# Attention by tiles of 416 and 256 tokens with one unit for the halo, instead of three tiles of 256 tokens

## The edit

The 672 tokens that are needed are computed in two tiles: tile A of 416 tokens (the halo's 160 and the first 256 of the core's own) and tile B of 256. Queries and recurrence input are computed for 288 tokens of tile A. The 32 halo queries of all 16 heads are one unit: `q` is set apart by GpSimd so that a head group's 4 heads by 32 queries fill the 128 rows. There is one plan, with 17 units in the order of blocks 1, 0, 2, 3, 4. The weights' rounding is cut into pieces, placed behind items, and VectorE now does the rest part of `w_out` too. The second tile of `x` is loaded at the start, on ScalarE's queue.

```diff
+    HALO = WIN + WARM
+    WIDE = HALO + TT
+    PAD = 2 * TT - WIDE
+    XPW_A = WARM + TT
-    UNITS = BLK * DC
+    UNITS = 1 + OB * DC
...
-        MID = [["v1_", "x1T0", "x1T1"], [], ["xp0", "xT0"], ["xp1", "xT1"], ["cT0"], ["cT1"], ["k0"], ["k1"],
-               ["oT0", "q0"], [], ["q1"], ["out0"], ["oT1", "v0", "out1"]]
-        FIRST = [["xT0", "xT1"], ["cT0"], ["cT1"], ["k0"], ["k1"], ["q0"], [], ["q1"], ["oT1", "v0", "out1"]]
-        ENDING = [["v1_", "x1T0", "x1T1"], [], ["xp0"], [], [], ["xp1"], [], [],
-                  ["oT0"], ["out0"], ["x1T0_"], [], ["oT1", "out1"], ["x1T1_"], ["xp0_", "xp1_"]]
-        BEFORE = [["xT0", "xT1"], ["cT0", "cT1"], ["k0", "k1"], ["q0", "q1"], ["v0", "v1"]]
+        BEFORE = [["xTA0", "xTA1", "xTA2", "xTA3"], ["cTA0", "cTA1", "cTA2", "cTA3"], ["kA0", "kA1", "kA2", "kA3"],
+                  ["qA0", "qA1", "qA2", "qA3"], ["v1"]]
+        MAIN = [["v2"], ["v0"], ["v3"], ["xTB0", "xTB1"], ["cTB0"], ["cTB1"], ["kB0"], ["qB0"], ["oT1", "kB1", "out1"],
+                ["oT0", "qB1"], ["out0"], ["x1T1", "v4"], ["x1T0"], ["oT2", "v5"], ["out2"], ["x1T2"], ["xpA0"],
+                ["oT3", "xpA1"], ["out3"], ["x1T3"], ["xpA2"], ["oT4", "xpA3", "out4"], ["x1T4", "xpB0", "xpB1"]]
+        BLOCK_ORDER = (1, 0, 2, 3, 4)
+        UNIT_LIST = [(j, w) for j in BLOCK_ORDER for w in (range(DC) if j > 0 else (0,))]
...
-            sp.dma_start(x_nat[0][:, :, :], x_tiles[0]).then_inc(x_in[0], 16)
+            sp.dma_start(x_nat[0][:, 1, :], x_tiles[0][:, 1, :]).then_inc(x_in[0], 16)
+            sp.dma_start(x_nat[0][P - WARM:P, 0, :], x_tiles[0][P - WARM:P, 0, :]).then_inc(x_in[0], 16)
...
+            act.dma_start(x_nat[1][:, :, :], x_tiles[1]).then_inc(x_in[1], 16)
...
+            for x in range(2):
+                nc.gpsimd.tensor_tensor(
+                    q_apart[x][:, :, :].rearrange("p r (g q) -> p r g q", g=DC),
+                    qT[x][:, :, 0:WARM].bitcast(F32).unsqueeze(2).to_broadcast([P, DC, DC, WARM]),
+                    q_mask[:, :].rearrange("p (g q) -> p g q", g=DC).unsqueeze(1).to_broadcast([P, DC, DC, WARM]),
+                    ALU.mult).then_inc(q_set_apart, 1)
...
+            def scores(U):
+                j, w = UNIT_LIST[U]
+
+                pe.wait_ge(exp_done, CREDIT + U - 1)
+                if j == 0:
+
+                    pe.wait_ge(q_set_apart, 2)
+                    for r in range(DC):
+                        last = three(scores_of(U)[0][:, r, PAD:2 * P], [t[:, r, :] for t in q_apart],
+                                     [t[:, r, PAD:2 * P] for t in kT], True, True)
+                    last.then_inc(scores_done, 1)
+                    return
...
+            for s, row in enumerate(rows):
+                for lag, stage in ((0, scores), (LAG_T, turn_probs), (LAG_V, probs_v)):
+                    if 0 <= s - lag < UNITS:
+                        stage(s - lag)
+                for item in row:
+                    if item.kind != "oT":
+                        emit(item)
```

More of the change, by code:

```diff
@@ L35 @@
 SPLIT = ("xT", "x1T", "cT", "q", "k", "oT")
+SOON = ("xT", "x1T", "xp")
 SBUF_FROM, SBUF_TO = 16512, 229344
@@ L43, in __init__ @@
         self.name, self.use, self.split = name, None, None
-        self.kind, self.w = name.rstrip("_")[:-1], int(name.rstrip("_")[-1])
+        self.kind, self.w = name.rstrip("0123456789"), int(name[-1])
+        self.wide = self.kind[-1] == "A"
+        if self.kind[-1] in "AB":
+            self.kind = self.kind[:-1]
 class Plan:
[L50 to L54, removed]
+    def __init__(self, slots):
+        self.slots, self.items, use, split = [[Item(name) for name in names] for names in slots], {}, 0, 0
+        for row in self.slots:
+            kinds = [0 if item.kind == "oT" else 1 if item.kind in SOON else 2 for item in row]
+            assert kinds == sorted(kinds)
             for item in row:
-                self.items[item.name], item.slot = item, s
+                self.items[item.name] = item
                 if item.kind != "oT":
@@ L60, in __init__, with __getitem__ @@
                     item.split, split = split, split + 1
[L61 to L73, removed]
+    def __getitem__(self, name):
+        return self.items[name]
 def block_kernel(nc, xseq, cond, firsts, signs, w_cond, w_qkv, w_out, w_x, w_h, b_h, w1, b1, w2, b2, out):
@@ L209, in block_kernel @@
     own_pred, a = put("own_pred", [P, P], a, I8)
+    halo_pred, a = put("halo_pred", [P, P], a, I8)
+    q_mask, a = put("q_mask", [P, P], a)
     small = {}
@@ new lines, in block_kernel, with emptied @@
+        BLOCK_ORDER = (1, 0, 2, 3, 4)
+        UNIT_LIST = [(j, w) for j in BLOCK_ORDER for w in (range(DC) if j > 0 else (0,))]
+        plan = Plan(BEFORE + MAIN)
+        before_rows, rows = plan.slots[:len(BEFORE)], plan.slots[len(BEFORE):]
+        assert len(rows) >= SLOTS and len(UNIT_LIST) == UNITS
+        W_QKV_READ = plan["v5"]
+        assert all(item.use <= W_QKV_READ.use for item in plan.items.values() if item.kind in ("cT", "k", "q", "v"))
+        TURNS = ("xT", "x1T")
+        def emptied(eng, name):
+            use = plan[name].use
+            eng.wait_ge(work_empty[use % 2], 1 + use // 2 + 1)
@@ new lines, in block_of, with units_through, turn_of, queries @@
+        def block_of(U):
+            return UNIT_LIST[U][0]
+        def units_through(j):
+            return 1 + max(U for U in range(UNITS) if block_of(U) == j)
+        def turn_of(j):
+            return BLOCK_ORDER.index(j)
+        def queries(j):
+            return slice(0, WARM) if j == 0 else slice(WARM, WARM + P) if j % 2 else slice(WARM + P, WARM + 2 * P)
+        def x1T_of(j):
+            tokens = queries(j)
+            return [t[:, :, tokens] for t in x1T_A] if j < 3 else \
+                [t[:, :, tokens.start - WARM:tokens.stop - WARM] for t in x1T_B]
@@ L403, in heads_of, with scores_of, place_of @@
             return [(2 * a + h % 2, 2 * b + h // 2) for h in range(GH)]
[L405 to L410, removed]
+        def scores_of(U):
+            all_s = score_bank[U % 2].rearrange("p b (h k) -> p (b h) k", h=2)
             first, second = all_s[:, :, 0:P], all_s[:, :, P:2 * P]
-            return (all_s, second, first) if par == 0 and u < DC else (all_s, first, second)
+            return (all_s, second, first) if block_of(U) == 3 else (all_s, first, second)
+        def place_of(item, part):
+            name, w, bank = item.kind, item.w, work_bank[item.use % 2]
+            if name == "x1T":
+                src = bank.rearrange("p (c t) -> p c t", c=DC)
+                return x1T_of(w)[part], src[:, :, P - WARM:P] if w == 0 else src
+            if name == "k" and item.wide:
+                return kT[part][:, w, PAD:PAD + WIDE], bank[:, 0:WIDE]
+            if name == "k":
+                return kT[part][:, 2 * w:2 * w + 2, 0:TT], bank.rearrange("p (c t) -> p c t", c=2)
+            if item.wide:
+                return qT[part][:, w, :], bank[:, 0:XPW_A]
+            return qT[part][:, 2 * w:2 * w + 2, WARM:XPW_A], bank.rearrange("p (c t) -> p c t", c=2)
         W2_AHEAD, W2_LO_AHEAD = 4, 2
@@ L458, in _ @@
             sp.dma_start(first_in[:, :], firsts).then_inc(flags_in, 16)
-            for n in range(1, NT):
+            for n in range(2, NT):
                 sp.dma_start(x_nat[n][:, :, :], x_tiles[n]).then_inc(x_in[n], 16)
@@ L611, in emit @@
                     for j in range(2):
-                        last = nc.scalar.activation(xT[0][:, 2 * w + j, :], bank[:, j * TT:(j + 1) * TT], ACT.Copy,
-                                                    scale=ys[:, 2 * w + j:2 * w + j + 1])
+                        last = nc.scalar.activation(dst[0][:, 2 * w + j, 0:TT], bank[:, j * TT:(j + 1) * TT], ACT.Copy,
+                                                    scale=factor[:, 2 * w + j:2 * w + j + 1])
                     last.then_inc(split_hi, 1)
[L615 to L621, removed]
-                    nc.scalar.activation(dst, src, ACT.Copy).then_inc(split_hi, 1)
[L623 to L630, removed]
@@ L658, in _ @@
             act.wait_ge(ys_set, 1)
-            for i, row in enumerate(before.slots):
+            for i, row in enumerate(before_rows):
                 if i == 1:
@@ new lines, in _ @@
+            for s, row in enumerate(rows):
+                for item in row:
+                    if item.kind == "oT" or item.kind in SOON:
+                        emit(item)
+                if s < UNITS:
+                    U = s
+                    act.wait_ge(max_ready, U + 1)
+                    act.wait_ge(turn_done, CREDIT + U + 1 - 4)
+                    if U == 0:
+                        act.wait_ge(w_lo, BY_VECTOR)
+                    for r in range(GH):
+                        last = nc.scalar.activation(
+                            probs[U % 4][:, r, :], scores_of(U)[1][:, r, :], ACT.Exp,
+                            bias=neg_max[:, U % 4, r:r + 1], scale=SCALE, accum_out=row_sum[:, U % 4, r:r + 1])
```

(183 more changed lines are left out.)

376 lines of the change are left out of this document (164 added, 212 removed).

## What the kernel has to compute

```python
def reference(x, cond, w_cond, w_qkv, w_out, Wx, Wh, b, W1, b1, W2, b2):
    ys = cond / sqrt(512)                                    # modulated product
    d = rsqrt((ys * ys) @ (w_cond * w_cond) + 1e-8)
    c = ((x * ys[:, None, :]) @ w_cond) * d[:, None, :]
    q, k, v = heads(c @ w_qkv)                               # 16 heads of 32
    # a query in a block of 128 sees the 128 keys up to itself: own block and the block before
    x = x + merge(softmax(band(q @ k.T / sqrt(32))) @ v) @ w_out
    xp = x @ Wx + b                                          # recurrence over the tokens
    h_t = tanh(xp_t + h_(t-1) @ Wh)
    return x + (relu(h @ W1 + b1) @ W2 + b2)                 # feed-forward
```

## The kernel as it stood

| | us |
|---|---|
| median of 3 runs | 433.4 (430.98 to 433.47) |
| the profiled execution | 433.54 |
| its span on the slowest core (core 6) | 431.7 |
| spans of the 8 cores | 422.9 to 431.7 |

### One profiled run, no edit

The page is one execution under the profiler, slowest core; times in us unless marked ns, Lnnn a source line. Parts: engine busy times, 40 slices in busy tenths (PEclk is TensorE's granted clock), DMA queues, the critical chain, the costliest instruction groups (busy, mean ns, idle before and its releaser), DMA issues.

```text
span 431.7 us, 7602 instructions; the slowest of 8 cores (422.9 to 431.7 us)
## 1 busy us (share of the span) xinstructions
PE 401.4 (93%) x2970; PEld 356.8 (83%) x2970; DVE 256.8 (59%) x748; ACT 185.4 (43%) x576; POOL 47.7 (11%) x43
## 2 busy tenths in 40 slices
PE   2999899999998988779999999999999999999993
PEld 2698788788876975579999999999999888888872
DVE  2754554587643574425888888888888862233321
ACT  4455522275313553125566555655666522222120
POOL 4204510032100225000000000000000140000000
PEclk9999999999999995888999999999999999999998
DMA  6963000000001930006500000000000100000002
GB/s 181 309 138 106 3 2 2 0 2 2 2 2 36 323 131 0 2 0 202 192 0 2 2 0 2 2 0 2 2 1 2 26 0 0 2 0 2 0 1 103
DMA packets 11466, 19.19 MB, mean 44 GB/s; under 512 B 3936, under 2 KB 3936, under 8 KB 10912
## 3 DMA queue, kind: packets, MB, share of 16 engines
q1 hardware_dynamic: 10816, 18.38, 13.7%
q0 software_dynamic: 80, 0.26, 0.4%
q10 hardware_dynamic: 528, 0.00, 0.1%
HBM read 17.59 MB, written 1.05 MB: 43 GB/s over the span
## 4 chain that ended last, share of the span: by engine, by line
PE 85%; DVE 5%; ACT 4%; issue 2%; DMA 2%; POOL 0%; SPq 0%; DVEq 0%; ACTq 0%
PE ps L1361 23%; PE ps L1170 13%; PE ps L1172 12%; PE ps L1171 12%; PE ps L1366 8%; PE ps L1285 2%; PE ps L1295 2%; PE ps L1312 2%; ACT probs L702 2%; DMA stage_probs<-w_cond 2%; PE ps L1264 2%; PE ps L1234 2%; PE ps L1235 1%; PE ps L1348 1%; PE ps L1238 1%
## 5 line engine op out<-in xcount | busy, mean ns | idle before, releaser
L1361 PE MATMUL ps<-states,w_h_hi 128*128 128x276 f32 (+1 forms) x560 | 136.1, 339 | 1.6 <-DVE states L982 1.6
L1366 PE MATMUL ps<-states,w_h_lo 128*128 128x138 f32 (+1 forms) x526 | 119.9, 228 | 0.0
L1361 PEld LDWEIGHTS ps<-states,w_h_hi 128*128 128x128 f32 x560 | 103.9, 190 | 2.0 <-issue 1.3
L1366 PEld LDWEIGHTS ps<-states,w_h_lo 128*128 128x128 f32 x526 | 101.7, 193 | 0.0
L725 ACT ACTIVATE states<-pre 128x138 fp32r<-128x138 f32 (+1 forms) x140 | 44.7, 319 | 56.8 <-DVE pre L975 49.6
L982 DVE TENSOR_TENSOR states<-pre,states 128x138 fp32r<-128x138 f32 (+1 forms) x144 | 42.9, 298 | 10.9 <-ACT pre L728 10.4
L969 DVE TENSOR_TENSOR pre<-ps,xp 128x138 f32<-128x138 f32 (+1 forms) x140 | 38.7, 297 | 12.4 <-PE ps L1366 12.2
L743 ACT ACTIVATE hid_tmp<-ps,b_T 128x512 f32<-128x512 f32 x16 | 18.8, 1176 | 57.4 <-PE ps L1172 57.4
L728 ACT ACTIVATE pre<-pre 128x138 f32<-128x138 f32 (+1 forms) x140 | 42.2, 302 | 0.0
L975 DVE TENSOR_TENSOR pre<-pre,ps 128x138 f32<-128x138 f32 (+1 forms) x140 | 40.9, 292 | 1.2
L702 ACT ACTIVATE probs<-ps,neg_max 128x128 f32<-128x128 f32 x80 | 28.3, 372 | 29.1 <-DVE neg_max L914 29.0
(11 more groups left out here) (167 smaller groups left out, 803.9 us busy)
## 6 DMA issues: line engine op xcount, KB each, us to landing
w_raw<-w SPq DMA_DIRECT2D x8, 1024.0 KB, 13.4
x_nat<-xseq SPq DMA_DIRECT2D x3, 512.0 KB, 10.5
stage_probs<-w_cond SPq DMA_DIRECT2D x4, 256.0 KB, 7.4
stage_own<-w_qkv SPq DMA_DIRECT2D x1, 1024.0 KB, 9.7
stage_q<-w_qkv SPq DMA_DIRECT2D x1, 1024.0 KB, 11.8
stage_v<-w_qkv SPq DMA_DIRECT2D x1, 1024.0 KB, 14.0
stage_probs<-w_out SPq DMA_DIRECT2D x8, 128.0 KB, 4.1
stage_own<-w_x SPq DMA_DIRECT2D x1, 1024.0 KB, 7.1
```

The source lines that it names most:

```text
L1361: nc.tensor.matmul(sums[m][:, :, cols], w_h_hi[:, k, m * P:(m + 1) * P], now[:, k, :, cols], start=(taken[m] == 0 and not lo_was_first), s ...
L1366: last = nc.tensor.matmul(sums[m][:, 0, cols], w_h_lo_sb[:, k, m * P:(m + 1) * P], now[:, k, 0, cols], start=False, stop=(taken[m] == DC))
```

## Forecast, written ahead of the run

TensorE was taken to set the pace up to the recurrence. 433.4 less 21 (15 projections, 6 units) less 10 (order) plus 1.5 (start) gave about 403 us, range 391 to 416.

## Measured

Run time went down by 8.1%.

The changed kernel takes 397.7 us where the kernel before takes 432.9 (430.98 to 433.47): the ratio is 0.9195, with a 95% interval of 0.9158 to 0.9233, some 35 us. In three of its four timed executions cores of one or both dies show a lower mean granted clock (0.91 instead of 0.98) and it took 412 to 413 us; the comparison leaves these out, and 397.7 is the time of the fourth, which is the profiled one (two further executions took 397.7 and 397.9). Spans of the cores: 392.9 to 396.0 us.

The account below looks back on a forecast made before the run.

Parts of the forecast that it names:

- TensorE sets the pace up to the recurrence: Up to the recurrence, near 196 us: TensorE is busy 14 of 15 us in most stretches and bounds the time.
- 15 us for the projections: Condition, k, q and recurrence input: 576 matmuls of 256 columns (69 us) become 54 us of wider and 256-column ones.
- 39 us of work: Last tile before the recurrence: counted slot by slot, some 39 us of work, which takes 64 us.
- 6 us for three units: Attention: twenty units become 17, three saved at 0.91 + 0.59 + 0.57 us each of TensorE's work.
- 10 us for the order: Last tile's bare drain: one pipeline of 17 units drains once, filled by recurrence input; about 10 us come back.
- 1 to 2 us at the start: Start: a loss, as 160 rows and a whole tile of x share the queues with the condition weight.
- The strongest way to the other side: From 60 us: short slots wait for VectorE and ScalarE, clock near 0.75, 437 us; slower by over 1% 0.04.

## Afterwards

### Why the prediction was right, and where a term was too small

**The forecast.** 403 us was forecast and 397.7 measured: a gain of 30 us forecast, of 35 found.

**The main cause.** TensorE runs 384 matmuls for the projections instead of 624. By the distances of their starts at the higher clock (0.11 us for a matmul of 32 to 208 columns, 0.12 at 256, 0.13 at 288, 0.19 at 416) that is some 54 us instead of 75, an estimate of 21 of the 35 us. 192 of the 240 came out because two tiles need 384 where three need 576. The other 48 were a second computation of the middle tile's recurrence input in the kernel before, 5.8 us that the change dropped on its way. With the large tile's projections cut into two streams each, the same columns in 192 matmuls more, the changed kernel's ratio to the kernel before went from 0.92 to 0.97, some 21 us back, of which 11.6 are the matmuls by those distances and the rest the lower clock behind them. So below some 256 columns the matmul is paid for, above it the column. The rival, that fewer columns alone are the gain, falls: the kernel before with 384 instead of 1024 columns in its halo tile's four products and the same number of matmuls took 442.3 us, 1.9% more than with all of them; its columns save some 2 us by the distances, and a lower clock cost more than that. The 48 alone were not taken out in a run.

**TensorE sets the pace up to the recurrence.** This held. Adding 6.4 us of columns to k and q of the large tile made the changed kernel 6.7 us slower, and the streams cut in two delayed the first scores and the last by the same 8.9 us.

**15 us for the projections.** This is the step that failed, by its size. The prices were right (0.19 and 0.13 us by the trace after), but the count was not: 576 matmuls were taken for the kernel before, and its trace has 624. At 0.12 us the 48 that were overlooked are 5.8 us, so the term is 21 us and not 15. That is about what the forecast of the gain fell short by. The repeat lies in the last tile's plan, where 39 us of work were counted and TensorE was busy 52.9 of the 62.4 us from 132 to 194.4, part of them at the lower clock (0.86 in the mean).

**6 us for three units.** Worked four times, the halo's unit made the kernel 16 to 18 us slower. Three units are 6.7 us of TensorE's work by their rows; some 4 us more was idle time around two slots that the experiment left bare, and a lower clock came with it. So the 6 us are borne out as TensorE's work by the rows, and not by a run; how much of the rest a better filled plan would keep wasn't tried.

**10 us for the order.** No run shows this term by itself. Of the 35 us, 21 for the projections and 6 for the units, less the 1.6 lost at the start, leave some 10, as forecast. The rows say how it came: up to the recurrence idle time went down only from 22.3 to 19.5 us, and the granted clock in the last stretch rose from 0.81 of 44.4 us to 0.96 of 38.8, by an estimate (the share of the clock that is missing, times the stretch) 8.4 us lost to the clock before and 1.6 after. So it came back mostly as clock, where the prediction spoke of drains and waits and named the low clock beside them. That order matters is shown: five slots without scores, put back with the same work, cost 9 us behind block 2 (407.0 us) and 8 to 9 behind the halo's unit (407.1 us). From 120 to 150 us the first of these showed a clock of 0.72 and 0.71 with TensorE busy 24.8 of 30 us, and the changed kernel 0.89 and 1.00 with 23.8. Whether two such drains would cost twice as much wasn't run.

**The sum.** The single prices (21 for the matmuls, 9 for a drain, 16 to 18 for the units) add up to more than 35 us. They aren't shares: each of these runs also shows a lower clock towards the recurrence than the changed kernel, and that stretch is the same one. The division by rows (21, 6, 10, less 1.6) fits the 35, but its last part is a remainder, so how the 35 us divide exactly stays open.

**1 to 2 us at the start.** This held: the first condition matmul starts at 17.3 instead of 15.7 us, later by 1.6.

**The strongest way to the other side** was that short slots keep the clock near 0.75 from 60 us on. It did not come, as the clock in the changed kernel was 1.00 in every stretch up to 120 us. Half of it was seen elsewhere: in the kernel before with short matmuls in its halo's tile a lower clock (0.939 in the mean instead of 0.973) ate what was saved and more, but there without the waits that this rival names. The recurrence and the feed-forward part were unchanged but for 1.4 us in the recurrence: the clock of its first 12 us was 0.72, before 0.89 in its first 16.

### What to carry to other kernels

Count the matmuls in the trace, by tiles and shapes, before pricing what a change takes out: the plan on paper had 576 and the kernel ran 624. Price a stream of matmuls by the distance of their starts at each width, and look for the width below which it stops falling: here some 256 columns. Merge streams that are shorter than that, and don't expect time from trimming columns below it. Then read the granted clock by stretch beside the busy share: work or bare slots put in early can be paid again later, at a lower clock.

### What was not expected of the hardware

The granted clock fell without a gap in TensorE's records. In the kernel before with fewer columns in its halo's tile it went from 1.00 to 0.50 behind a stream of 32-column matmuls, on all eight cores between 29 and 33 us, with TensorE shown busy 4.70 of 4.70 us before it on the slowest of them. The 512-column matmuls that followed then ran at the lower level too, one every 0.43 instead of 0.23 us. With the streams cut in two the clock stayed at 0.50 for 16 us of back-to-back work, 144-column matmuls for the most part, on the slowest core, where in the changed kernel the 288-column ones behind the same 1.9 us wait were back at the higher level after some 6 us; but on one of the eight cores the clock did not fall behind that wait, and the same 144-column streams ran at 1.00. At the lower level the 32- and 144-column matmuls start every 0.21 us instead of 0.11.
